# Expert numbers read four at a time, and row pairs transposed three ahead, in a two-block transformer kernel

### Which function is being tuned?

```python
x = x + L0_attn(layernorm(x))          # T = 2048 tokens, D = 128
x = x + L0_ffn(layernorm(x))           # E = 64, K = 6, H = 96
x = x + L1_attn(layernorm(x))
x = x + L1_ffn(layernorm(x))           # E = 8, K = 2, I = 512

def L0_ffn(x):
    scores = sigmoid(x @ gate_w)
    _, topk_idx = top_k(scores + gate_bias, 6)
    topk_w = take_along_axis(scores, topk_idx)
    topk_w = topk_w / (topk_w.sum(-1) + 1e-20) * 2.5
    mask = zeros((T, E)).at[token, topk_idx].set(topk_w)
    for g, u, d, m in experts:
        routed += (silu(x @ g) * (x @ u)) @ d * m
    return routed + silu(x @ sh_gate) * (x @ sh_up) @ sh_down

def L1_ffn(x):
    w, idx = top_k(softmax(x @ gate_w.T), 2)
    ...
```

### What was edited?

The table is laid out by pair and side (even tiles of all pairs, then odd tiles), so that four pairs' numbers of one side lie next to one another. The function `numbers` reads four entries with one call and without the range checks, and SyncE, ScalarE, TensorE and GpSimd call it every fourth pair. A third XQ buffer, which lies over the first 256 columns of TQ, and a transposing distance of three pairs replace two buffers and a distance of two; the PSUM banks of the transposes stay two. ScalarE issues the load of an odd tile ahead of the copy of the pair before, not behind it. The last block of the diff that concerns GpSimd moves the scatters of chunk 0 ahead of two scalings, and those of chunk 2 ahead of the last scaling.

```diff
@@ -102,7 +102,7 @@
     c["tileno"] = np.tile(np.arange(TILES1), (P, 1))
     c["tok"] = P * np.arange(NT + 1)[None, :] + p[:, None]
     c["base0"] = np.tile(T * np.arange(E0) + 1, (P, 1))
-    c["jno"] = p[:, None] + P * np.arange(2)[None, :]
+    c["jno"] = 2 * p[:, None] + np.arange(2)[None, :]
     c["before"] = p[:, None] < p[None, :]
     c["onesb"] = np.ones((P, P))
     return np.concatenate([np.asarray(c[n], np.float32) for n, _ in F32_COLS + BF_COLS], 1)
@@ -213,7 +213,7 @@
         experts = ExitStack()
         W0D = sb("W0D", [H0, E0, P], f32, experts)
         XP = [sb(f"XP{i}", [P, 2, P], f32, experts) for i in range(NXP)]
-        XQ = [sb(f"XQ{i}", [P, 2 * P], f32, experts) for i in range(2)]
+        XQ = [sb(f"XQ{i}", [P, 2 * P], f32, experts) for i in range(2)] + [TQ[:, 0:2 * P]]
         WQ = [sb(f"WQ{i}", [P, 2 * H0], f32, experts) for i in range(4)]
         SP2 = [sb(f"SP{i}", [H0, CH], f32, experts) for i in range(2)]
         HP2 = [sb(f"HP{i}", [H0, CH], f32, experts) for i in range(2)]
@@ -300,6 +300,13 @@
         def pair_banks(u):
             return bank(2 * (u % 3), 2)
 
+        def numbers(engine, row, side, i, n, top):
+
+            at = (2 * row + side) * P + i
+            return nc.values_load_multi_w_load_instructions(
+                table[0:1, at:at + n], engines=(engine,), min_val=0, max_val=top,
+                skip_runtime_bounds_check_because="DVE bounds every number of the table to the blocks and experts there are")[1]
+
         @block.sync
         def _(sp):
             def load(dst, src, name="loaded"):
@@ -356,12 +363,16 @@
             sp.wait_ge(sem("o_psum"), 2 * NC)
             load(W0D[:, :, :], a["w0d"], "w0d_loaded")
 
+            blocks = ()
+
             def pair_in(i):
 
+                nonlocal blocks
+                if i % 4 == 0:
+                    blocks = numbers(mybir.EngineType.SP, 1, 0, i, 4, BLOCKS0)
                 if i >= NXP:
                     sp.wait_ge(sem("pair_turned"), i - NXP + 1)
-                block = sp.value_load(table[0:1, 2 * P + 2 * i:2 * P + 2 * i + 1], min_val=0, max_val=BLOCKS0)
-                sp.dma_start(XP[i % NXP][:, 0, :], slots0_dram[ds(block, 1)].squeeze(0)).then_inc(
+                sp.dma_start(XP[i % NXP][:, 0, :], slots0_dram[ds(blocks[i % 4], 1)].squeeze(0)).then_inc(
                     sem(f"xp_loaded{i % NXP}"), 16)
 
             def pair_out(i):
@@ -650,15 +661,11 @@
                 for k in range(2):
                     x = slice(k * P, (k + 1) * P)
                     w = WQ[(2 * i + k) % 4]
-                    mm(PS[0:H0, (2 + i % 2) * BANK + k * P:(2 + i % 2) * BANK + (k + 1) * P], w[:, 0:H0], XQ[i % 2][:, x],
+                    mm(PS[0:H0, (2 + i % 2) * BANK + k * P:(2 + i % 2) * BANK + (k + 1) * P], w[:, 0:H0], XQ[i % 3][:, x],
                        start=True, stop=True)
-                    last = mm(PS[0:H0, (4 + i % 2) * BANK + k * P:(4 + i % 2) * BANK + (k + 1) * P], w[:, H0:2 * H0], XQ[i % 2][:, x],
+                    last = mm(PS[0:H0, (4 + i % 2) * BANK + k * P:(4 + i % 2) * BANK + (k + 1) * P], w[:, H0:2 * H0], XQ[i % 3][:, x],
                               start=True, stop=True)
                 last.then_inc(sem("pair_gates"), 1)
-
-            def pair_experts(i):
-
-                return [pe.value_load(table[0:1, 2 * i + k:2 * i + k + 1], min_val=0, max_val=E0 - 1) for k in range(2)]
 
             def pair_down(i, experts):
 
@@ -675,14 +682,16 @@
             pe.wait_ge(sem("table_ready"), 1)
             pair_turned(0)
             pair_turned(1)
+            pair_turned(2)
             pair_gates(0)
             for i in range(PAIRS0):
-                experts = pair_experts(i)
+                if i % 4 == 0:
+                    experts = [numbers(mybir.EngineType.PE, 0, k, i, 4, E0 - 1) for k in range(2)]
                 if i + 1 < PAIRS0:
                     pair_gates(i + 1)
-                if i + 2 < PAIRS0:
-                    pair_turned(i + 2)
-                pair_down(i, experts)
+                if i + 3 < PAIRS0:
+                    pair_turned(i + 3)
+                pair_down(i, [experts[k][i % 4] for k in range(2)])
 
             def chunk_turned(n, name, q, b):
 
@@ -928,12 +937,16 @@
                 nc.scalar.copy(YP[i % NYP][:, :, :], PS[:, (6 + i % 2) * BANK:(6 + i % 2) * BANK + 2 * P].rearrange(
                     "p (k d) -> p k d", d=P)).then_inc(sem("yp_ready"), 1)
 
+            blocks = ()
+
             def odd_in(i):
 
+                nonlocal blocks
+                if i % 4 == 0:
+                    blocks = numbers(mybir.EngineType.Activation, 1, 1, i, 4, BLOCKS0)
                 if i >= NXP:
                     act.wait_ge(sem("pair_turned"), i - NXP + 1)
-                block = act.value_load(table[0:1, 2 * P + 2 * i + 1:2 * P + 2 * i + 2], min_val=0, max_val=BLOCKS0)
-                act.dma_start(XP[i % NXP][:, 1, :], slots0_dram[ds(block, 1)].squeeze(0)).then_inc(
+                act.dma_start(XP[i % NXP][:, 1, :], slots0_dram[ds(blocks[i % 4], 1)].squeeze(0)).then_inc(
                     sem(f"xp_loaded{i % NXP}"), 16)
 
             act.wait_ge(sem("table_ready"), 1)
@@ -946,10 +959,10 @@
                     act.wait_ge(sem("pair_hidden"), i - 1)
                 A(SP2[i % 2][:, 0:2 * P], PS[0:H0, (2 + i % 2) * BANK:(2 + i % 2) * BANK + 2 * P], ACT.Silu).then_inc(
                     sem("pair_silu"), 1)
+                if i + NXP < PAIRS0:
+                    odd_in(i + NXP)
                 if i >= 1:
                     pair_out(i - 1)
-                if i + NXP < PAIRS0:
-                    odd_in(i + NXP)
             pair_out(PAIRS0 - 1)
 
             def chunk_out(n, q, b):
@@ -1091,10 +1104,12 @@
             pool.wait_ge(sem("w0gu_loaded"), 16)
             pool.wait_ge(sem("table_ready"), 1)
             for j in range(2 * PAIRS0):
-                expert = pool.value_load(table[0:1, j:j + 1], min_val=0, max_val=E0 - 1)
+                if j % 8 == 0:
+                    experts = [numbers(mybir.EngineType.Pool, 0, k, j // 2, 4, E0 - 1) for k in range(2)]
                 if j >= 4:
                     pool.wait_ge(sem("pair_gates"), j // 2 - 1)
-                gp.tensor_copy(WQ[j % 4][:, :], W0GU[:, ds(expert, 1), :].squeeze(1)).then_inc(sem("wq_ready"), 1)
+                gp.tensor_copy(WQ[j % 4][:, :], W0GU[:, ds(experts[j % 2][j // 2 % 4], 1), :].squeeze(1)).then_inc(
+                    sem("wq_ready"), 1)
 
             for i in range(NYP):
                 pool.wait_ge(sem(f"yp_kept{i}"), 16 * ((PAIRS0 + NYP - 1 - i) // NYP))
@@ -1136,13 +1151,13 @@
                     chunk_scale(2 * q - 3, "moments3", q - 2)
                 chunk_scale(2 * q - 2, "moments2", q - 1)
                 gathers(q, TOP0, 4 * TOP0)
+            pool.wait_ge(sem("padded"), 48)
+            chunk_dispatch(0)
             chunk_scale(2 * NC - 3, "moments3", NC - 2)
             chunk_scale(2 * NC - 2, "moments2", NC - 1)
-            pool.wait_ge(sem("padded"), 48)
-            chunk_dispatch(0)
             chunk_dispatch(1)
+            chunk_dispatch(2)
             chunk_scale(2 * NC - 1, "moments3", NC - 1)
-            chunk_dispatch(2)
             chunk_dispatch(3)
             pool.wait_ge(sem("x_kept"), 16 * NC)
 
@@ -1390,9 +1405,9 @@
             def pair_turned_out(i):
 
                 dve.wait_ge(sem("pair_turned"), i + 1)
-                if i >= 2:
-                    dve.wait_ge(sem("pair_gates"), i - 1)
-                v.tensor_copy(XQ[i % 2][:, :], PS[:, (i % 2) * BANK:(i % 2) * BANK + 2 * P]).then_inc(sem("xq_ready"), 1)
+                if i >= 3:
+                    dve.wait_ge(sem("pair_gates"), i - 2)
+                v.tensor_copy(XQ[i % 3][:, :], PS[:, (i % 2) * BANK:(i % 2) * BANK + 2 * P]).then_inc(sem("xq_ready"), 1)
 
             match = XT[:, 0:TOP0 * E0].rearrange("p (k e) -> p k e", e=E0)
             MATCHES = 3 * NT + 5
@@ -1426,14 +1441,15 @@
 
             pair_turned_out(0)
             pair_turned_out(1)
+            pair_turned_out(2)
             for i in range(PAIRS0):
                 dve.wait_ge(sem("pair_silu"), i + 1)
                 if i >= 2:
                     dve.wait_ge(sem("pair_down"), i - 1)
                 TT(HP2[i % 2][:, 0:2 * P], PS[0:H0, (4 + i % 2) * BANK:(4 + i % 2) * BANK + 2 * P], SP2[i % 2][:, 0:2 * P],
                    ALU.mult).then_inc(sem("pair_hidden"), 1)
-                if i + 2 < PAIRS0:
-                    pair_turned_out(i + 2)
+                if i + 3 < PAIRS0:
+                    pair_turned_out(i + 3)
                 if 2 <= i < 2 + MATCHES:
                     weights_matched(i - 2)
 
```

### What does the profiler show before the change?

How to read it: one execution, slowest core, us unless ns; L and a number is a source line. 1 busy time by engine, 2 the same in 40 slices (tenths; PEclk the granted TensorE clock), 3 DMA queues, 4 the chain that set the end, 5 groups by cost and what they waited for, 6 DMA issues and landing times.

```text
span 1053.0 us, 18639 instructions
## 1 busy us (share of the span) xinstructions
PE 744.9 (71%) x5996; PEld 431.5 (41%) x5996; DVE 691.4 (66%) x1389; ACT 442.8 (42%) x570; POOL 393.6 (37%) x505
## 2 busy tenths in 40 slices
PE   3533699989998998945757778850456365199992
PEld 2201222322232232222547777740233242199992
DVE  5688899999999999936335554323665754334442
ACT  1350388867876876830213333320100101155550
POOL 5000000024423621646423333337765733635553
PEclk9855699999999999976979999985565566589997
DMA  4999999999991100151464444422111101123335
GB/s 134 279 279 279 279 339 334 283 282 288 286 301 38 44 4 7 44 133 37 154 234 120 121 121 123 133 79 53 48 52 41 49 30 40 49 38 46 53 51 135
DMA packets 79485, 143.17 MB, mean 136 GB/s; under 512 B 10320, under 2 KB 73136, under 8 KB 77632
## 3 DMA queue, kind: packets, MB, share of 16 engines
q1 hardware_dynamic: 55088, 119.33, 38.7%
q0 software_dynamic: 12784, 17.40, 7.4%
q10 hardware_dynamic: 11520, 5.25, 1.9%
HBM read 116.76 MB, written 101.34 MB: 207 GB/s over the span
## 4 chain that ended last, share of the span: by engine, by line
PE 52%; DVE 23%; POOL 8%; issue 7%; DMA 4%; ACT 3%; SPq 1%; POOLq 1%; DVEq 0%
PE PS L518 10%; PE PS L825 6%; PE PS L503 6%; PE PS L493 6%; PE PS L653 5%; DVE PS L1319 4%; PE PS L655 3%; PE PS L835 3%; POOL GB L1110 3%; DVE XQ L1395 3%; POOL slots_scratch L1076 2%; DVE small L1244 2%; DVE hm L1227 2%; DMA XP<-slots_scratch 2%; PE PS L641 2%
## 5 line engine op out<-in xcount | busy, mean ns | idle before, releaser
L903 ACT ACTIVATE PB<-PS 128x1024 f32<-128x1024 f32 x256 | 262.1, 1025 | 116.9 <-PE PS L503 107.7
L1319 DVE TENSOR_SCALAR PS<-PS 128x1024 f32<-128x1024 f32 x256 | 301.6, 1227 | 11.3 <-PE PS L493 7.8
L518 PE MATMUL PS<-PB,VS 128*32 128x256 f32 x2048 | 165.6, 396 | 0.6 <-ACT PB L903 0.6
L1076 POOL DMA_INDIRECT slots_scratch<-XN,slot x96 | 93.7, 976 | 59.8 <-ACT PB L903 38.7
L503 PE MATMUL PS<-QM,KP 64*128 64x512 bf16 x512 | 101.4, 393 | 14.4 <-DVE PS L1319 14.3
L1097 POOL COPY WQ<-W0GU 128x192 f32 x160 | 60.1, 376 | 125.6 <-PE PS L655 97.4
L1110 POOL DMA_INDIRECT GB<-y_scratch,slotc x96 | 91.7, 955 | 36.3 <-issue 28.6
L493 PE MATMUL PS<-QS,KP 64*128 64x512 bf16 x512 | 100.6, 390 | 5.3 <-DVE QM L1261 2.9
L1395 DVE COPY XQ<-PS 128x256 f32<-128x256 f32 x80 | 34.0, 425 | 97.7 <-PE PS L641 97.7
L1085 POOL TENSOR_TENSOR X<-X,TQ 128x256 f32<-128x256 f32 x8 | 5.8, 725 | 220.1 <-DVE TQ L1270 220.1
L653 PE MATMUL PS<-XQ,WQ 128*96 128x128 f32 x320 | 65.9, 288 | 30.6 <-DVE XQ L1395 23.1
(11 more groups left out here) (264 smaller groups left out, 1222.2 us busy)
## 6 DMA issues: line engine op xcount, KB each, us to landing
y_scratch<-YP SPq DMA_DIRECT2D x80, 128.0 KB, 1.8
slots_scratch<-slots_scratch SPq DMA_DIRECT2D x1, 8768.0 KB, 32.6
W0GU<-in_w0gu SPq DMA_DIRECT2D x1, 6144.0 KB, 51.9
XP<-slots_scratch ACTq DMA_DIRECT2D x80, 64.0 KB, 2.1
XP<-slots_scratch SPq DMA_DIRECT2D x80, 64.0 KB, 1.9
W1GU<-in_w1gu SPq DMA_DIRECT2D x1, 4096.0 KB, 13.1
W0D<-in_w0d SPq DMA_DIRECT2D x1, 3072.0 KB, 16.7
XG<-slots_scratch SPq DMA_DIRECT2D x39, 68.5 KB, 2.0
```

What stands on the lines that cost most here:

```text
L518: last = mm(PS[32 * j:32 * j + 32, at + q.start:at + q.stop], VS[:, n, g * HG + j, :], PB[u // 2 % 3][:, 2 * (j % 2) + j // 2, q], start=( ...
L903: A(PB[u // 2 % 3][:, 2 * hp:2 * hp + 2, :], pair_banks(u).rearrange("p (j q) -> p j q", j=2), ACT.Exp).then_inc(sem("exp_done"), 1)
L1076: gp.indirect_dma_start(slots0_dram.rearrange("b p d -> (b p) d"), bass.IndirectOffsetOnAxis(ap=slot0[:, t, k:k + 1], axis=0), XN[:, t, 0: ...
L1319: TS_(pair_banks(u), pair_banks(u), 4.0, 0.0, ALU.mult, ALU.max).then_inc(sem("relu_done"), 1)
```

### What were the times without the change?

| | |
|---|---|
| median of 3 runs | 1056.11 us (1055.42 to 1058.74) |
| the profiled execution, its own time | 1054.79 us |
| its span in the profile | 1053.0 us |
| TensorE busy | 744.9 us (71%) |
| VectorE busy | 691.4 us (66%) |
| ScalarE busy | 442.8 us (42%) |
| GpSimd busy | 393.6 us (37%) |
| chain that ended last, by engine | TensorE 52%, VectorE 23%, GpSimd 8%, issue 7%, DMA 4%, ScalarE 3% |

### What was predicted before the run?

The prediction took TensorE to set the pace of the expert-pair stage without being full. Gains of 20.9 + 7.3 = 28 us, 3 for overlap and 0.3 for scatters, minus 2 for the stall, made 29 us: 1027 us, range 1010 to 1043.

### Faster or slower?

Faster: a run takes 3.5% less time than it did.

The changed kernel takes 1020.38 us (1016.57 to 1021.92, 4 runs) against 1057.05 us (1055.42 to 1058.74) of the kernel before in the same comparison: a ratio of 0.9648, 95% interval 0.9616 to 0.9679. That is 36.7 us faster. The forecast was 1027 us, with a range of 1010 to 1043.

What follows compares the result with a forecast made beforehand.

Steps and rivals of the forecast that it cites:

- The gap ahead of the gates: Pair stage, TensorE: 0.57 us idle in the row shown, from its two checked reads and the XQ copy; both would go.
- the late copy to XQ: Pair stage: the copy comes only after TensorE's transposes of the same round; the change makes XQ ready a round earlier.
- The size of the gain in the stage: Pair stage, 538 to about 703 us: periods of 2.19 and 1.97 us a pair go to 1.72, saving 28 us, plus overlap.
- 45 pairs while VectorE matches weights: Earlier part of the pair stage: about 45 pairs go from 2.19 to 1.72 us each, a gain of 20.9 us.
- 29 later ones: Later part of the pair stage, without matching: 29 pairs go from 1.97 to 1.72 us each, a gain of 7.3 us.
- 3 us for overlap: Pair stage, TensorE: back-to-back matmuls overlap their modelled ends, estimated at 3 us more gain.
- The slack of the other engines: Pair stage: engines behind TensorE have slack, with VectorE busy 1.20 us a pair, ScalarE 0.74 and GpSimd 0.78.
- One pair less done before the stall: Pair stage, row-load wait until 537.86 us: looking further ahead, TensorE stops with one pair less done, minus 2 us.
- The scatters moved up: GpSimd's idle 13 us before 894.64: scatters fill it, but the last eight wait for slots; path gains 0.3 us.

### Why was the prediction right in sign and range, and where it missed?

**The main cause.** The kernel became 36.7 us faster because TensorE no longer runs two single table reads with range checks between one pair's down product and the next pair's gates. With these reads alone put back into the changed kernel it took 1055.3 us, a ratio of 0.9995 (0.9974 to 1.0015) to the kernel before: the whole gain was gone. The profile shows it directly: in 71 of 79 rounds of the kernel before, the first weight load of the gates starts within 0.15 us of the end of the last check (median 0.135 us). Of what the reads cost in time, the checks are the larger part: with the reads single but unchecked the kernel took 1031.3 us. The length of the pair stage, from the first to the last copy of a result out of PSUM, gives the sizes: 180.1 us in the kernel before, 148.9 us in the changed one; 181.8 us with TensorE's reads single and checked, 157.3 us with them single and unchecked. So the checks cost 24.5 us over 80 pairs, 0.31 us a pair for four check instructions, and the grouping by four brings 8.4 us more. How the gain divides depends on the order in which the parts are taken away: the reads' own length shows only in part, as matmuls run meanwhile. The third buffer and the distance of three add a third of the gain, but only once the checked reads are gone.

**The gap ahead of the gates.** The gap is TensorE's idle time between one pair's down product and the next pair's gates. The forecast took the gap for two things at once, the reads and the late copy to XQ, and said that both would go. Both are real, but they run side by side, and only the longer counts. The transposing distance of three with a third buffer, put alone into the kernel before, brought nothing (stage 180.8 us, and 1060.2 us in all, 0.4% slower). The grouped reads with the old distance of two brought two thirds (1032.4 us, stage 160.0 us, all late rounds 1.85 us). On top of the reads, the distance is worth 11.1 us of the stage. The forecast had no way of its own to rank them, though the trace held one: the gates began 0.56 us behind the end of the copy that was named as releaser, whereas in the kernel that truly waits for this copy the weight load follows it by 0.05 us. More directly, in this same round of the kernel before the two reads start at 564.2 and 565.0 us and the last check at 565.5, and the gates start at 565.73 us. The Trainium skill, page "Perfetto Trace Analysis", section "Sequencer Loop", says that a sequencer, which reads an engine's program, pushes engine instructions into a queue but starts executing control instructions itself. If it does so one after the other, the matmuls behind a read and its checks can't be queued until these are done. The trace agrees, with the 0.135 us from the last check to the weight load, and so do the runs, with a stage of 181.8 us against 157.3 us for the checks alone.

**The size of the gain in the stage.** The forecast took TensorE's busy time, 1.72 us a pair, as the new period for 45 pairs while VectorE matches weights (one more operation of it in each round, until about pair 54) and 29 later ones, and added 3 us for overlap: 31 us. (Its term for the 45 pairs, from the rounded periods, is 21.2 us and not 20.9.) The stage gained 31.2 us, but not in those parts. Late in the stage a pair takes 1.59 us (13 rounds in 20.67 us), less than the busy time. In a run of matmuls without a gap two start every 0.22 us (642.75, 642.96, 643.18 us in the changed kernel), so the 14 of a pair need 1.54 us; but a record of two lasts 0.38 us, so ahead of every gap some 0.16 us of modelled end counts as busy. With 1.59 us, 29 pairs then gain 0.38 us each, 11.0 us and not 7.3. While VectorE matches weights a pair takes 1.77 us, more than forecast, because every fourth round still holds two grouped reads and lasts about 2.2 us against 1.6 of the others; 45 pairs gain 0.42 us each, 18.9 us and not 20.9. These two terms make 29.9 of the 31.2 us; the separate 3 us for overlap were already in the late one. Counted by the copies of the results instead, the first ten rounds, with the wait for the first row load in them, gave 2.0 us (33.7 to 31.7), the next 45, until the matching ends, 20.1 us (99.2 to 79.1), and the last 24 gave 9.1 us (47.1 to 38.1). That the forecast's 31 us met the measured 31.2 is thus in part luck: the misses of its terms cancelled. The page "Perfetto Trace Analysis" of the Trainium skill, section "Identifying the Most-Contended Engine", says that the busy share of matmuls is not a good measure of how close one is to the roofline, because pipelined instructions look smaller in the trace. That it is no good measure, this trace agrees; but here the busy time errs the other way, 1.72 us against a round of 1.54 us.

**The slack of the other engines.** The forecast said that the engines behind TensorE have slack, so that only TensorE's reads matter. With SyncE's, ScalarE's and GpSimd's reads single and checked again, together with ScalarE's order and the old place of the scatters, the stage took 150.0 us and the kernel 1025.8 us (ratio 0.9730, 0.9694 to 0.9765). This held: 30.1 of 31.2 us of the stage come from TensorE's reads and the transposing distance. Outside the stage less is settled: the whole kernel was 5.4 us slower than the changed one, by medians of two comparisons. Against the kernel with only the scatters put back, timed in the same comparison, it was 1.8 us slower.

**One pair less done before the stall.** Early in the stage TensorE waits for a row load that lies behind the big weight loads. The forecast took off 2 us, since with a distance of three TensorE stops there with one pair less done. The trace shows the mechanism: the load lands at 537.05 us after and at 537.86 us before, with 3 copies of results made from 515 us on and not 4, and the wait is 12.6 and not 9.5 us. By an estimate from the rounds above its cost is one more round behind the stall, 1.5 to 1.8 us. The kernel before with the third buffer and the distance of three alone comes nearest to isolating it: its first ten rounds took 34.6 us against 33.7, 0.9 us more, in one profile of each.

**The scatters moved up.** The scatters of rows for the second mixture were moved ahead of scalings in GpSimd's program. The forecast gave this 0.3 us of path, as the last eight scatters wait for the last slots, the row numbers from VectorE, anyway. GpSimd indeed idles 9.66 us ahead of these eight now, and their end follows the slots by 11.2 us and not 11.4. With the scatters put back alone, the second mixture began at 886.9 us, against 887.6 us with them moved up: no gain on the path. The median with them back was 1023.9 us, 3.5 us higher than the changed kernel's, in another comparison, and the ratios to the kernel before, 0.9709 (0.9686 to 0.9732) against 0.9648 (0.9616 to 0.9679), lie apart. The path up to there doesn't explain this; it stays open.

**The rest.** The total gain is 36.7 us by the medians and 34.3 us by the two profiled spans, of which 31.2 us are the pair stage. From the last store's copy to the end, 352.5 us before and 349.3 us after, 3.2 us remain. In the six experiment kernels this part takes 350.2 to 353.6 us, whether the scatters are moved or not (the mean is 351.2 us in the four profiled kernels with the scatters moved up, and 351.3 us in the four without): it spreads by itself by more than 3 us, so these 3 us, and the 2 us between spans and medians, are attributed to nothing in the change.

### What carries over to other kernels?

Count the register reads and range checks in the program of the engine that sets the pace: they take no busy time in a profile, though it lists them by their source line, and on TensorE 160 single checked reads cost 33 us more here than 40 grouped unchecked ones, while three other engines' hid in slack. If a gap begins well after the end of the operation named as its releaser (here the weight load came 0.20 us behind it late in the stage and 0.45 us while VectorE matched weights, by medians, and 0.05 us in a true wait), look for control instructions in that engine's own order. Of two waits side by side the shorter gives nothing alone: after the longer one is gone, look for the next before giving up a change that did nothing alone.

### What did the runs show of the hardware that I had not expected?

Unchecked reads cost little time late in the stage, since matmuls run meanwhile; with the checks the sequence outgrows what the matmuls cover. A check isn't longer than a read: on TensorE a read of one number takes 0.30 us and its two check instructions 0.15 and 0.02 us (medians of 160). From the start of the first read of a pair to the gates it is 1.44 us with checks and 0.83 us without, late in the stage. A round there with two single unchecked reads takes 1.62 us (130 matmul records in 15 us), only 0.08 us over a round with none (1.54 us). With two checks behind each read it takes 1.93 us (109 records in 15 us): 0.31 us more for four check instructions. The stretch with checks, in the changed kernel with TensorE's reads single and checked:

```profile
650.00:665.00 15.00, 13.21 (x109) 12.08 (x107) 5.86 (x17) 5.65 (x15) 4.77 (x16) 1.00 0.48 135
```

and the same stretch without the checks:

```profile
650.00:665.00 15.00, 14.85 (x130) 14.41 (x129) 6.93 (x19) 6.93 (x19) 5.91 (x19) 1.00 0.60 165
```

A grouped read of two times four numbers isn't free: late in the stage its round is 1.76 us from 642.52 us on and 1.68 us the next two times, 0.14 to 0.22 us over a round without, so that four reads by one instruction save almost nothing there against four single unchecked ones. It is 2.2 us against 1.6 us while VectorE matches weights. The grouped read itself is no longer then: its median is 332 ns in both parts. What comes later is its start. TensorE's program computes the address of the down product's weights ahead of the next read, and this waits for the hidden values HP from VectorE, where a matching operation now stands before HP. One such round of the changed kernel, from gates to gates:

```profile
559.07 0.38 PE L664 MATMUL PS<-XQ,WQ 128*96 128x128 f32 x2
559.17 0.61 DVE L1424 TENSOR_TENSOR XT<-keyed,tops 128x384 f32<-128x384 f32 x1
559.71 0.41 DVE L1449 TENSOR_TENSOR HP<-PS,SP 96x256 f32<-96x256 f32 x1
...
561.34 0.43 PE L664 MATMUL PS<-TQ,WQ 128*96 128x128 f32 x2 [0.38 <-POOL WQ L1111]
```

HP ends at 560.12 us, the address computation (two FUSED_REGOPS of L676) starts 0.04 us later, the reads start at 560.46 and 560.85 us, and the gates at 561.34 us. Over all such rounds between 560 and 635 us, it is 0.97 us from the gates to the end of HP and 1.23 us from there to the next gates; late in the stage it is 0.51 and 1.18 us (medians of 10 and of 3 rounds). So almost all of the half microsecond lies ahead of the read. With single unchecked reads, a pair takes 1.90 us in the matching part and 1.62 us later. There the reads lengthen too, from 0.83 to 1.00 us between the start of the first and the gates; why, stays open.
